# A graph network's neighbour gather: row numbers read 32 and 16 to a load, columns spread evenly over slots, more tiles off GpSimd

## The diff under test

A load of row numbers fills 32 registers on ScalarE and 16 on VectorE where it filled 8. The columns of a tile are no longer copied in groups of eight that fall on slots, but spread over its slots to within one column. A tile of ScalarE takes 6 slots in layer one and 5 in the others (8 and 6 before), one of VectorE 16 and 9 (24 and 11 before). So ScalarE has 33 tiles in layer one and 39 in each other layer (24 and 33 before), and VectorE 12 and 22 (8 and 18 before). With SyncE's 13, 58 tiles of layer one and 74 of each other layer are not gathered by GpSimd (45 and 64 before). VectorE also reads the output positions of two slots in one load, every second slot. In layer one the steps that turn, land and use a tile of VectorE come one slot later.

```diff
@@ -36,10 +36,11 @@
 NQ = NT // GT
 FREES = 2
 LOADS = 8
+READS = {"act": 32, "dve": 16}
 SYNC_TILES = (13, 13)
-COLUMNS = {"act": (GT - 2, (8, 6)), "dve": (GT - 3, (24, 11))}
+COLUMNS = {"act": (GT - 2, (6, 5)), "dve": (GT - 3, (16, 9))}
 TURN, LAND, USE = 2, 4, 8
-TURN_1, LAND_1, USE_1 = 3, 5, 9
+TURN_1, LAND_1, USE_1 = 4, 6, 10
 WIN = 16
 KEYS = R * WIN
 BN = 8
@@ -73,12 +74,17 @@
     found = []
     while steps:
         first = len(found) * steps
-        at = [first + k * steps * LOADS // P for k in range(P // LOADS)]
+        at = [first + k for k in range(steps)]
         use = at[-1] + (USE_1 if who == "dve" and kind == 0 else USE)
         if use >= NQ - 1:
             break
         found.append((use * GT + t, at))
     return found
+
+
+def columns_in(at, k):
+
+    return range(-(-k * P // len(at)), -(-(k + 1) * P // len(at)))
 
 
 def owners(kind):
@@ -701,19 +707,22 @@
                 take(dve, added)
                 nc.vector.tensor_tensor(here, here, ps_o[b][:, at:at + WIN], ALU.add).then_inc(added, 1)
 
-            def copy_columns(n, e):
-
-                b = n % 2
-                if e == 0:
-                    dve.reg_add(idx_of[b], idx_of[b], 16)
-                    dve.wait_ge(dve_idx_in[b], dve.snap(idx_of[b]))
-                    dve.sem_inc(dve_step, 1)
-                    take(dve, dve_step)
-                node = load_value(dve, dve_row_idx[0:1, b, e:e + LOADS], 0, N - 1,
-                                  "the graph's edges join its nodes")
-                for j in range(LOADS):
-                    ins = nc.vector.tensor_copy(dve_cols[:, b, e + j:e + j + 1], h_t[:, bass.ds(node[j], 1)])
-                if e + LOADS == P:
+            nodes = []
+
+            def copy_columns(n, columns):
+
+                b, reads = n % 2, READS["dve"]
+                for e in columns:
+                    if e == 0:
+                        dve.reg_add(idx_of[b], idx_of[b], 16)
+                        dve.wait_ge(dve_idx_in[b], dve.snap(idx_of[b]))
+                        dve.sem_inc(dve_step, 1)
+                        take(dve, dve_step)
+                    if e % reads == 0:
+                        nodes[:] = load_value(dve, dve_row_idx[0:1, b, e:e + reads], 0, N - 1,
+                                              "the graph's edges join its nodes")
+                    ins = nc.vector.tensor_copy(dve_cols[:, b, e:e + 1], h_t[:, bass.ds(nodes[e % reads], 1)])
+                if e == P - 1:
                     ins.then_inc(dve_cols_ready, 1)
 
             def land_columns(n, tile):
@@ -724,6 +733,8 @@
             idx_of = [dve.alloc_register(f"dve_idx_done{b}") for b in range(2)]
             for reg in idx_of:
                 dve.reg_mov(reg, 0)
+
+            starts = []
 
             def slot(q, look):
 
@@ -737,7 +748,9 @@
                         lo, hi, r = STARTS[group], (STARTS + [NQ])[group + 1], group % 2
                         which_bucket(lo, hi)
                 if 2 <= q < NQ + 2:
-                    start = load_bases(dve, (q - 2) * GT, GT)
+                    if q % 2 == 0:
+                        starts[:] = load_bases(dve, (q - 2) * GT, 2 * GT)
+                    start = starts[q % 2 * GT:(q % 2 + 1) * GT]
                     if q % 2 == 0 or q - 2 == NQ - 1:
 
                         take(dve, o_full[out_bank(q - 2)])
@@ -771,9 +784,8 @@
                     dve.wait_ge(added, 1)
                     dve.sem_inc(o_free[out_bank(q - 2)], 1)
                 for n, (tile, at) in enumerate(column_tiles("dve", 0 if look else 1)):
-                    for k in range(P // LOADS):
-                        if at[k] == q:
-                            copy_columns(n, k * LOADS)
+                    if q in at:
+                        copy_columns(n, columns_in(at, at.index(q)))
                     if not look and at[-1] + LAND == q:
                         land_columns(n, tile)
 
@@ -943,18 +955,21 @@
                 act.dma_start(dve_row_idx[0:1, b, :], src[tile * P:(tile + 1) * P].rearrange("(o e) -> o e", o=1))\
                    .then_inc(dve_idx_in[b], 16)
 
-            def copy_columns(n, e):
-
-                b = n % 2
-                if e == 0:
-                    act.wait_ge(act_idx_in[b], act.snap(idx_of[b]))
-                    act.sem_inc(act_step, 1)
-                    take(act, act_step)
-                node = load_value(act, act_row_idx[0:1, b, e:e + LOADS], 0, N - 1,
-                                  "the graph's edges join its nodes")
-                for j in range(LOADS):
-                    ins = nc.scalar.copy(act_cols[:, b, e + j:e + j + 1], h_t[:, bass.ds(node[j], 1)])
-                if e + LOADS == P:
+            nodes = []
+
+            def copy_columns(n, columns):
+
+                b, reads = n % 2, READS["act"]
+                for e in columns:
+                    if e == 0:
+                        act.wait_ge(act_idx_in[b], act.snap(idx_of[b]))
+                        act.sem_inc(act_step, 1)
+                        take(act, act_step)
+                    if e % reads == 0:
+                        nodes[:] = load_value(act, act_row_idx[0:1, b, e:e + reads], 0, N - 1,
+                                              "the graph's edges join its nodes")
+                    ins = nc.scalar.copy(act_cols[:, b, e:e + 1], h_t[:, bass.ds(nodes[e % reads], 1)])
+                if e == P - 1:
                     ins.then_inc(act_cols_ready, 1)
 
             def land_columns(n, tile, kind):
```

## The computation

```python
def _rgcn_layer(x, src, dst, edge_type, W, W_root, b):
    out = x @ W_root + b
    x_src = x[src]
    for r in range(R):
        mask = (edge_type == r).astype(x.dtype)
        agg = jax.ops.segment_sum(x_src * mask[:, None], dst, num_segments=n)
        cnt = jax.ops.segment_sum(mask, dst, num_segments=n)
        mean = agg / jnp.maximum(cnt, 1.0)[:, None]
        out = out + mean @ W[r]
    return out
...
for i in range(L):
    h = _rgcn_layer(h, src, dst, edge_type, Ws[i], W_roots[i], bs[i])
    if i < L - 1:
        h = jax.nn.relu(h)
return _layernorm(x + h, axis=-1)
```

## Baseline

| what | before |
|---|---|
| time, median of 3 runs | 3079.57 us (3078.16 to 3083.25) |
| span of the profiled execution (its own time, first to last instruction) | 3078.3 us |
| PE busy | 2081.1 us (68%) |
| DVE busy | 1939.5 us (63%) |
| ACT busy | 1789.1 us (58%) |
| POOL busy | 2208.1 us (72%), of it 1453.3 us in 1536 gathers of layers two and three and 752.4 us in 787 of layer one |
| mean granted TensorE clock | 0.811 |

### Profiler output for the unedited kernel

The page is one execution under the profiler, slowest core; times in us unless marked ns, Lnnn a source line. Parts: engine busy times, 40 slices in busy tenths (PEclk is TensorE's granted clock), DMA queues, the critical chain, the costliest instruction groups (busy, mean ns, idle before and its releaser), DMA issues. The chain is left out here.

```text
span 3078.3 us, 105650 instructions
## 1 busy us (share of the span) xinstructions
PE 2081.1 (68%) x13186; PEld 1912.5 (62%) x13186; DVE 1939.5 (63%) x11430; ACT 1789.1 (58%) x12593; POOL 2208.1 (72%) x2338
## 2 busy tenths in 40 slices
PE   7977777777777565666666666666566666666666
PEld 6956666666666555656555655555556655665566
DVE  5556667666665346666666666655666666666665
ACT  1056667666655256666666666636666666566664
POOL 6647777777777477777777777747777777777772
PEclk9979999999988777777777777787777777777778
DMA  3112222222222222222222222222222222222232
GB/s 105 50 31 56 56 56 56 56 56 56 57 55 54 78 62 55 56 56 56 56 56 56 55 56 55 56 82 56 55 56 56 56 56 56 56 55 56 56 97 63
DMA packets 114561, 180.88 MB, mean 59 GB/s; under 512 B 43542, under 2 KB 73616, under 8 KB 113856
## 3 DMA queue, kind: packets, MB, share of 16 engines
q0 software_dynamic: 74336, 152.39, 19.0%
q1 hardware_dynamic: 39252, 21.65, 2.5%
q10 hardware_dynamic: 268, 0.07, 0.0%
HBM read 164.33 MB, written 9.60 MB: 57 GB/s over the span
## 5 line engine op out<-in xcount | busy, mean ns | idle before, releaser
L481 POOL DMA_INDIRECT ring<-node_table,src_t x1536 | 1453.3, 946 | 526.1 <-issue 343.4
L956 ACT COPY act_cols<-h_t 128x1 f32 x11520 | 1224.0, 187 | 509.7 <-issue 481.8
L1246 PE MATMUL ps_a<-onehot,ring 128*128 128x128 f32 x4992 | 878.8, 331 | 904.1 <-PEq L300 832.4
L1246 PEld LDWEIGHTS ps_a<-onehot,ring 128*128 128x128 f32 x4992 | 764.6, 234 | 980.0 <-issue 898.5
L691 DVE TENSOR_SCALAR onehot<-iota,key,weight 128x128 f32<-128x128 f32 x2496 | 887.4, 369 | 353.2 <-DVEq L300 341.6
L715 DVE COPY dve_cols<-h_t 128x1 f32 x5632 | 675.3, 154 | 519.8 <-issue 286.4
L481 POOL DMA_INDIRECT ring<-in_x,src_t x787 | 752.4, 956 | 294.4 <-issue 180.5
L1262 PE MATMUL ps_o<-sums,w_rel 128*128 128x128 f32 x4944 | 886.4, 355 | 7.8 <-PEq L300 7.3
L1262 PEld LDWEIGHTS ps_o<-sums,w_rel 128*128 128x128 f32 x4944 | 868.7, 272 | 11.6 <-issue 10.8
L985 ACT COPY sums<-ps_a 128x512 f32<-128x512 f32 x624 | 365.8, 586 | 461.1 <-ACTq L300 430.6
L702 DVE TENSOR_TENSOR out_t<-out_t,ps_o 128x16 f32 x2496 | 439.0, 176 | 44.8 <-DVEq L300 27.2
(11 more groups left out here) (156 smaller groups left out, 637.9 us busy)
## 6 DMA issues: line engine op xcount, KB each, us to landing
ring<-node_table SPq DMA_DIRECT2D x3328, 0.5 KB
ring<-in_x SPq DMA_DIRECT2D x1664, 0.5 KB
ring<-node_table,src_t POOLq DMA_INDIRECT x1536
ring<-in_x,src_t POOLq DMA_INDIRECT x787
node_table<-ring SPq DMA_DIRECT2D x24, 256.0 KB
out_rows<-ring SPq DMA_DIRECT2D x12, 256.0 KB
w_rel<-in_L_gnn_Ws SPq DMA_DIRECT2D x3, 512.0 KB
act_row_idx<-in_src ACTq DMA_DIRECT2D x90, 0.5 KB
```

Of the source, the lines that this page charges most:

```text
L481: nc.gpsimd.indirect_dma_start(out=ring[:, q % G, t, :], out_offset=None, in_=source, in_offset=bass.IndirectOffsetOnAxis(ap=src_t[:, q * ...
L956: ins = nc.scalar.copy(act_cols[:, b, e + j:e + j + 1], h_t[:, bass.ds(node[j], 1)])
L1246: ins = nc.tensor.matmul(ps_a[b][:, t * KEYS:(t + 1) * KEYS], ring[:, q % G, t, :], onehot[:, b, t, :], start=True, stop=True)
```

## Measured

Change in run time: +6.8%.

| | before | after |
|---|---|---|
| time, median | 3080.91 us (4 runs, 3078.16 to 3083.25) | 3289.92 us (4 runs, 3285.10 to 3293.17) |
| span of the profiled execution | 3078.3 us | 3286.6 us |
| gathers of GpSimd, layer one / each other layer | 787 / 768 | 774 / 758 |
| mean granted TensorE clock | 0.811 | 0.788 |

The ratio of after to before is 1.0682 (95% interval 1.0669 to 1.0695): the change makes the kernel 209 us slower.

A forecast was written before the change was run, and what follows sets the result against it. The prediction took GpSimd's gathers to bound all three layers: 33 fewer gathers save 42 us, reduced by 4 us for slots in which a gather comes late. It forecast 3041 us, between 3031 and 3068.

The forecast's parts named there:

- GpSimd's gathers bound all three layers: All layers: GpSimd's gathers set the time, at 1.29 us each in layer one and 1.27 us in layer two.
- Only 0.6 us of GpSimd's idle time is a wait for ring slots, so the consumers keep up: Layer two, GpSimd before gathers: only 0.6 us waits for ScalarE's queue that gives slots back, so consumers keep up.
- VectorE waits 0.47 us a slot for free one-hot buffers, so it has room: Layer two, VectorE: 70.6 us of waits in 150 slots, 0.47 us each, can take the added copies if longer loads stay cheap.
- A load of 16 or 32 costs little more than one of 8: Row-number loads: longer ones cost little more than 0.47 us (ScalarE) or 0.59 us (VectorE), while loads per slot fall.
- The rival: Loads cost by the number, 1.18 us for 16 on VectorE; its slots reach about 4.75 us, time about 3100 us; slower 0.10.
- ScalarE takes the columns of layer one without cost: Layer one, ScalarE: no cost was entered for its added columns; the slot sums of copies and loads were for layer two.
- 33 gathers fewer, 42 us off the path: GpSimd, all layers: 13 fewer gathers at 1.29 us and 20 at 1.27 us take 42 us off the path setting the end.

## Afterwards

### Why the prediction was wrong

The prediction was 3041 us, between 3031 and 3068; measured were 3289.9 us. The main cause of the loss is the tiles moved off GpSimd: their columns went to engines that could not take them in without a longer slot. With the longer loads, the even spread and the paired output positions kept and only the numbers of tiles put back, the kernel took 3070.2 us, so the added tiles cost 220 us. VectorE's made layers two and three longer: with them alone put back the kernel took 3135.4 us, and these layers fell from 1013.6 and 1013.5 to 939.4 and 940.0 us. ScalarE's made layer one longer: with them alone put back the kernel took 3209.3 us, and layer one fell from 941.0 to 864.4 us.

Point by point:

- *GpSimd's gathers bound all three layers.* Not quite true even before. The first sum of a layer's last slot came 5 us behind the last gather in layer one and 8 to 10 us in the others, so consumers and gathers were nearly level. But in layer two VectorE's stream was full already, at 4.67 us a slot; 768 gathers at 1.25 us each give 4.62 us a slot. In the kernel with the tiles of before, the longer loads and the paired positions TensorE's sums in layer two did wait for the gathers; the lag was 4 us in each layer, and layers two and three were 5 us shorter than before.
- *Only 0.6 us of GpSimd's idle time is a wait for ring slots, so the consumers keep up.* This reading failed. The ring holds 26 slots, so a consumer may fall behind for a whole layer before GpSimd is held up. After the change GpSimd's gathers in the same 700 us of layer two wait 0.3 us for the queue of ScalarE that gives slots back, with the consumers 90 us behind at the end of each layer. The place to look was the lag at the end of the layer.
- *VectorE waits 0.47 us a slot for free one-hot buffers, so it has room.* This is the step that broke the sum for layers two and three. The idle time before the one-hots, 70.6 us in 150 slots, is not spare: the sequencer is in it with the load of four output positions, 344 ns, and the semaphores. In the 700 us of these slots VectorE stood for 1.6 us in all before a semaphore that was not yet set. With no room, 2.6 more columns a slot at 0.115 us (0.30 us) and 0.06 us more of loads (1.21 to 1.27 us a slot) go straight into the slot. That makes 0.36 us; the slot grew from 4.67 to 5.01 us, 0.34 us, and 208 slots of it are 71 us. The two layers grew by 67.7 and 68.5 us. Nor had ScalarE room for all of its share: with VectorE's added tiles alone put back it set the slot of layer two at 4.64 us, where that kernel's 762 gathers need 4.58.
- *A load of 16 or 32 costs little more than one of 8.* The prediction hung on this, with the other case as its rival. Loads cost by the number: 597 ns for 8 and 1099 for 16 on VectorE, 546 for 8 and 1967 for 32 on ScalarE. Either half of the argument would have saved layers two and three: an estimate from these durations is that a load of 16 at the price of 8 would have taken 0.38 us of loads out of VectorE's slot, against 0.30 us of added copies. Both failed. The rival had the price right and still gave only 3100 us. It put VectorE's slot at about 4.75 us, which needs most of the 0.47 us as room: its own 0.31 us of copies and 0.19 us of loads make 4.70 us with that room and 5.17 us on a full slot of 4.67. And it gave layer one no loss.
- *ScalarE takes the columns of layer one without cost.* Not worked out at all, and wrong. ScalarE's added columns there are 5.3 a slot. With them put back to before and VectorE's kept, layer one fell from 941.0 to 864.4 us. ScalarE copies them between the evictions and the look-up casts that TensorE waits for. It does wait in that layer, for TensorE's turned tiles, so part of the added work goes into waiting time: from 300 to 1000 us these waits fell from 87.6 to 50.2 us. Neither ScalarE's stream nor VectorE's is full there (in these 700 us they stand for 40 and 65 us before a semaphore that is not yet set), and how the loop with TensorE turns the rest into the 73 us of the layer stays open.
- *33 gathers fewer, 42 us off the path.* The 1.29 and 1.27 us a gather came from windows with a pause between layers in them; the pace is 1.25 us, which makes 41 us. GpSimd did get ahead: it kept that pace and ended each layer about 90 us before the consumers, from 5 to 10 us. None of it reached the end, since GpSimd's next layer waits for the table of this one.

The share of busy time misled too. In layer two VectorE shows 67% (532.87 us in 800) while it sets the pace, and GpSimd, with 76%, does not. The Trainium skill, Perfetto Trace Analysis, section Identifying the Most-Contended Engine, takes occupancy as the measure for VectorE, ScalarE and GpSimd. With the profile's busy share as occupancy that would name GpSimd here, and the runs decide against it: the rest of VectorE's slot is register loads and register arithmetic, which its busy time leaves out. The Trainium skill, DMA: Bandwidth & Descriptors, section Latency and other measured facts, gives a register load a floor of about 600 ns. This case agrees at 8 numbers on VectorE (597 ns), but 4 took 345 ns and 16 took 1099: here the size sets the price.

### What to carry to other kernels

A deep ring hides a consumer that is too slow: whether a producer is the bound is read from the lag between its last item and the consumer's last, not from its waits for free slots. Idle time that a profile puts down to an engine's own sequencer is spare only if the trace shows no register load or register arithmetic in it; a per-slot sum of an engine has to hold those too. And where two engines are level, moving work from one to the other gains at most their difference, while whatever exceeds it is paid in every slot.

### What the runs showed of the hardware

A load of registers from memory costs about 60 ns a number over a small fixed part: on VectorE 345 ns for 4, 597 for 8 and 1099 for 16; on ScalarE 546 for 8 and 1967 for 32. With its share of the load, a column copied by a register's number costs VectorE about 0.18 us (0.115 us from one copy to the next and 0.069 for the load), and ScalarE about 0.15 us (0.093 and 0.061), though each copy moves one number per partition.
